# A macaron block (FFN, gated linear attention, FFN): the gated attention output goes back to another buffer, its split parts lie dense per head, and the last pass has its own order of work

### What is the reference?

```python
x = x + 0.5 * ffn(layernorm(x), w_gate, w_up, w_down)   # x: (4, 256, 512)
x = x + attn(layernorm(x), Wq, Wk, Wv, Wo, Wg, Win, dt_bias, A_log_bias, gnorm_w)
x = x + 0.5 * ffn(layernorm(x), w_gate, w_up, w_down)   # the same weights again
# attn: 32 query heads, 8 kv heads, head size 128, chunks of 128 tokens
...
y = (y_intra + y_inter).reshape(B, L, H, D).transpose(0, 2, 1, 3)
rms = jnp.sqrt(jnp.mean(jnp.square(y), axis=-1, keepdims=True) + RMS_EPS)
y = y / rms * gnorm_w
gate = (hidden_states @ Wg.T).reshape(B, L, H, D)
y = y * (gate * jax.nn.sigmoid(gate))      # "z" in the kernel
return y.reshape(B, L, H * D) @ Wo.T
# ffn: weights rounded to -1, 0, 1 times a scale; (x Wg) * (x Wu), then the down product
```

### Which lines change?

- z's tile comes back from DRAM into its own slot of `z` (4 slots) instead of into `z_t_lo`; the block transposes are staged in the memory of `z_t_lo` instead of `z_t_hi`.
- `z_t_hi` and `z_t_lo` are laid out head by head, 128 tokens side by side in each, where before the four heads of a token lay side by side. The write of the low part becomes four VectorE instructions, one for each head. The block transpose writes its tile with each block's 32 tokens of one head side by side.
- The tanh of a gate, which writes a slot of z, waits for the low part of the tile four before it (before: for its block transpose).
- The last pass has lists of its own (`LAST`) for all engines, with four gate products of the second FFN ahead of its main loop instead of two, and the FFN's weights (`ternary`) are loaded in three steps of that list.

```diff
@@ -189,7 +189,7 @@
 GATE_AHEAD = FT - (NT - HEADSTART)
 GATE_LEAD = 4
-EARLY_GATES = 2
+EARLY_GATES = 4
 LATER_GATES = {1: 7, 2: 8, 4: 9, 5: 10}
@@ -354,7 +354,7 @@
         pe.wait_ge(self.norm.lo_done.sem, self.norm.lo_done.now(0, HEADSTART))
-        self.product(pe, 0, 0, i, self.gate_bank[i], self.gate_ready)
+        self.product(pe, 0, 0, i, (self.gate_bank + self.down_bank)[i], self.gate_ready)
@@ -939,35 +939,52 @@
 def steps(text):
-    return [(s[0], int(s[1:].rstrip("+-")), s[-1] if s[-1] in "+-" else "") for s in text.split()]
+    return [(s[0], int(s[1:].rstrip("+")), s.endswith("+")) for s in text.split()]
...
 ORDER = {
     "tensor": steps(
         "S1 G2 S2 Y0 S3 R7 S4 Y1 G3 R8 Y2 S5 R9 G4 Y3 O0 O1 S6 S7 G5 Y4 G6 G7 R0+ S8 S9 O2 Y5 R1+ S10 R2+ O3 "
-        "S11 Y6 R3+ O4 Y7 N0- N1- G0+ R4+ O5 N2- N3- R5+ O6 F0- F1- R6+ G1+ O7 S0+"),
+        "S11 Y6 R3+ O4 Y7 G0+ R4+ O5 R5+ O6 R6+ G1+ O7 S0+"),
     "scalar": steps(
-        "K8 G4 W0+ K9 Y3 E6 E7 G5 Y4 W1+ T2 G6 E8 W2+ R0+ E9 G7 E10 T3 Y5 E11 R1+ T4 K0+ Y6 K1+ R2+ T5 E0+ Y7 "
-        "N0- N1- R3+ G0+ K2+ T6 N2- N3- R4+ K3+ R5+ K4+ T7 K5+ R6+ G1+ E1+ W3+ E2+ E3+ G2+ Y0+ R7+ E4+ Y1+ "
-        "K6+ E5+ G3+ R8+ K7+ T0+ Y2+ R9+ T1+"),
+        "K8 G4 W0+ K9 Y3 E6 E7 G5 Y4 W1+ T2 G6 E8 W2+ R0+ E9 E10 T3 G7 Y5 E11 R1+ T4 K0+ Y6 K1+ R2+ T5 E0+ Y7 "
+        "R3+ G0+ K2+ T6 R4+ K3+ R5+ K4+ T7 K5+ R6+ G1+ E1+ W3+ E2+ E3+ G2+ Y0+ R7+ E4+ Y1+ K6+ E5+ G3+ R8+ "
+        "K7+ T0+ Y2+ R9+ T1+"),
     "vector": steps(
-        "A6 P4 C7 Y1 Z1 A7 L6 P5 T0 L7 C8 G3 A8 T1 C9 G4 Y2 A9 L8 L9 Z2 X0 B0- X1 B1- P6 Y3 G5 Z3 P7 W1+ T2 "
-        "G6 Y4 P8 C0+ P9 Z4 T3 G7 X2 B2- P10 C1+ Y5 A0+ Z5 A1+ T4 P11 L0+ X3 B3- Y6 C2+ L1+ A2+ Z6 N0- T5 X4 "
-        "N1- C3+ G0+ Y7 L2+ Z7 N2- N3- D0- T6 D1- A3+ C4+ X5 D2- D3- L3+ A4+ C5+ X6 A5+ T7 L4+ L5+ G1+ X7 P0+ "
-        "C6+ P1+ P2+ P3+ G2+ Y0+ Z0+"),
+        "A6 P4 C7 Y1 Z1 A7 L6 P5 T0 L7 C8 G3 A8 T1 C9 G4 Y2 A9 L8 L9 Z2 X0 X1 P6 Y3 G5 Z3 P7 W1+ T2 G6 Y4 P8 "
+        "C0+ P9 Z4 T3 G7 X2 P10 C1+ Y5 A0+ Z5 A1+ T4 P11 L0+ X3 Y6 C2+ L1+ A2+ Z6 T5 X4 C3+ G0+ Y7 L2+ Z7 T6 "
+        "A3+ C4+ X5 L3+ A4+ C5+ X6 A5+ T7 L4+ L5+ G1+ X7 P0+ C6+ P1+ P2+ P3+ G2+ Y0+ Z0+"),
     "gpsimd": steps(
-        "W3 Y0 M3 Y1 R7 R8 Y2 R9 M4 Y3 M5 W0+ M6 Y4 M7 W2+ R0+ Y5 N0- N1- R1+ Y6 N2- N3- M0+ R2+ Y7 R3+ R4+ "
-        "R5+ R6+ M1+ M2+"),
+        "W3 Y0 M3 Y1 R7 R8 Y2 R9 M4 Y3 M5 W0+ M6 Y4 M7 W2+ R0+ Y5 R1+ Y6 M0+ R2+ Y7 R3+ R4+ R5+ R6+ M1+ M2+"),
     "sync": steps(
-        "R1 Z0 R2 T0 K0+ Z1 T1 G0+ Q0+ Z2 R3 T2 Z3 T3 Z4 R0+ T4 F0- Z5 T5 O0+ Z6 V0+ T6 Z7 T7"),
+        "R1 Z0 R2 T0 K0+ Z1 T1 G0+ Q0+ Z2 R3 T2 Z3 T3 Z4 R0+ T4 Z5 T5 O0+ Z6 V0+ T6 Z7 T7"),
+}
+LAST = {
+    "tensor": steps(
+        "S1 G2 S2 Y0 S3 R7 Y1 S4 G3 R8 S5 Y2 R9 G4 Y3 O0 S6 S7 O1 Y4 S8 G5 S9 S10 Y5 O2 S11 Y6 O3 N0 G6 Y7 N1 "
+        "N2 G7 N3 O4 O5 F0 F1 F2 O6 O7 F3"),
+    "scalar": steps(
+        "G4 K8 Y3 K9 E6 E7 E8 E9 T2 Y4 E10 G5 Y5 T3 E11 Y6 T4 G6 N0 N1 N2 Y7 T5 G7 N3 T6 T7"),
+    "vector": steps(
+        "A6 P4 C7 Y1 L6 Z1 A7 G3 C8 L7 A8 T0 P5 C9 Y2 G4 A9 T1 L8 L9 Z2 X0 B0 P6 Y3 P7 P8 Z3 T2 X1 P9 P10 Y4 "
+        "G5 Z4 T3 X2 B1 P11 N0 Y5 B2 Z5 N1 X3 N2 B3 T4 D0 D1 N3 G6 Y6 T5 G7 Y7 D2 D3 Z6 X4 X5 Z7 T6 T7 X6 X7"),
+    "gpsimd": steps(
+        "W3 Y0 M3 Y1 R7 R8 Y2 R9 M4 Y3 N0 M5 M6 M7 Y4 Y5 N1 N2 N3 Y6 Y7"),
+    "sync": steps(
+        "R1 Z0 T0 Z1 R2 T1 R3 F0 Z2 T2 Z3 T3 Z4 T4 F1 Z5 T5 F2 Z6 T6 Z7 T7"),
 }
@@ -981,11 +998,8 @@
         yield what, n, 0
     for g in range(KVH):
-        for what, n, when in ORDER[engine]:
-            if when == "+" and g + 1 < KVH:
-                yield what, n, g + 1
-            elif not when or when == "-" and g + 1 == KVH:
-                yield what, n, g
+        for what, n, ahead in (ORDER if g + 1 < KVH else LAST)[engine]:
+            yield what, n, g + ahead
@@ -1042,8 +1056,8 @@
     rot_a, rot_b = sb("rot_cos", [P, 2, HALF]), sb("rot_sin", [P, 2, HALF])
     z = sb("z", [P, 4, REP, D])
-    (z_hi, z_blocks), (z_lo, z_t) = (both(n, [P, NZ, P, REP], f"{n}_f32") for n in ("z_t_hi", "z_t_lo"))
-    z_blocks, z_t = ([a[:, n, :, :].rearrange("p t h -> p (t h)") for n in range(NZ)] for a in (z_blocks, z_t))
+    z_hi, (z_lo, z_blocks) = sb("z_t_hi", [P, NZ, REP, P], F32R), both("z_t_lo", [P, NZ, REP, P], "z_blocks")
+    z_blocks = [z_blocks[:, n, :, :].rearrange("p h t -> p (h t)") for n in range(NZ)]
@@ -1088,6 +1102,15 @@
         m = g * NT + n
         return m % NZ, m // NZ + 1
+
+    def z_flat(n):
+        return z[:, n % 4, :, :].rearrange("p h d -> p (h d)")
+
+    def landed(n):
+        return z_flat(n).rearrange("p (i h a) -> p h i a", i=NSQ, h=REP)
+
+    def by_head(part):
+        return part.rearrange("p h (i a) -> p h i a", i=NSQ)
@@ -1143,7 +1166,9 @@
             elif what == "F":
                 until(sp, rot_ready, g + 1, 0)
-                sp.dma_start(q[0][:, :, :].rearrange("p a b -> p (a b)"), ternary[0]).then_inc(q_loaded[0], 16)
+                for name in ("", "g", "kgo")[n]:
+                    until(sp, lo_done[name], g + 1, 0)
+                sp.dma_start(q[n][:, :, :].rearrange("p a b -> p (a b)"), ternary[n]).then_inc(q_loaded[n], 16)
             elif what == "Z":
@@ -1152,7 +1177,7 @@
                 sp.wait_ge(z_written[slot], 16 * use)
                 for j in range(NSQ):
-                    sp.dma_start(z_t[slot][j * SQ:(j + 1) * SQ, :].rearrange("c (i n) -> c i n", i=NSQ),
+                    sp.dma_start(z_flat(n)[j * SQ:(j + 1) * SQ, :].rearrange("c (i n) -> c i n", i=NSQ),
                                  z_dram[slot, :, j * P:(j + 1) * P].rearrange("(i c) n -> c i n", i=NSQ)
@@ -1160,11 +1185,6 @@
                              g_dram[g * REP:(g + 1) * REP, n * L:(n + 1) * L].partition_broadcast(P)
                              ).then_inc(ld_rows[n % 2].sem, 16)
-
-        for name in "kgo":
-            until(sp, lo_done[name], KVH, 0)
-        for m in range(1, 3):
-            sp.dma_start(q[m][:, :, :].rearrange("p a b -> p (a b)"), ternary[m]).then_inc(q_loaded[m], 16)
@@ -1242,7 +1262,7 @@
                 m = mul_at("G", g, n)
                 act.wait_ge(mul_ready.sem, m + 1)
-                until(act, blocks_done, g, n - 3)
+                until(act, zlo_done, g, n - 3)
                 act.activation(z[:, n % 4, :, :].rearrange("p h e -> p (h e)"), mul_bank[m % 2][:, :], ACT.Tanh,
@@ -1255,9 +1275,10 @@
                 slot, use = z_slot(g, n)
                 act.wait_ge(z_read[slot], 16 * NSQ * use)
-                act.activation(z_hi[:, slot, :, :].rearrange("p t h -> p (t h)"), z_t[slot], ACT.Copy,
+                act.activation(by_head(z_hi[:, slot, :, :]), landed(n), ACT.Copy,
                                scale=gnorm[:, 0:1]).then_inc(zhi_done.sem, 1)
             elif what == "N":
+                until(act, y_ready, g, NT)
                 head.hi(act, n, n)
@@ -1310,15 +1331,17 @@
                 until(dve, z_done, g, n + 1)
                 slot_free(dve, g, n)
-                dve.transpose(out=z_blocks[slot].rearrange("p (j a h) -> p j h a", j=NSQ, h=REP),
+                dve.transpose(out=z_blocks[slot].rearrange("p (j h a) -> p j h a", j=NSQ, h=REP),
                               in_=z[:, n % 4, :, :].rearrange("p h (j c) -> p j h c", j=NSQ)).then_inc(blocks_done.sem, 1)
             elif what == "T":
                 slot, _ = z_slot(g, n)
                 until(dve, zhi_done, g, n + 1)
-                dve.scalar_tensor_tensor(out=z_lo[:, slot, :, :].rearrange("p t h -> p (t h)"), in0=z_t[slot],
-                                         scalar=gnorm[:, 0:1],
-                                         in1=z_hi[:, slot, :, :].rearrange("p t h -> p (t h)").bitcast(F32),
-                                         op0=ALU.mult, op1=ALU.subtract).then_inc(zlo_done.sem, 1)
+                for h in range(REP):
+                    head_columns = lambda part: part[:, slot, h, :].rearrange("p (i a) -> p i a", i=NSQ)
+                    last = dve.scalar_tensor_tensor(out=head_columns(z_lo), in0=landed(n)[:, h, :, :],
+                                                    scalar=gnorm[:, 0:1], in1=head_columns(z_hi).bitcast(F32),
+                                                    op0=ALU.mult, op1=ALU.subtract)
+                last.then_inc(zlo_done.sem, 1)
             elif what == "X":
@@ -1330,6 +1353,7 @@
                 head.normalize(dve, n, n, 0)
             elif what == "D":
+                until(dve, y_ready, g, NT)
                 head.lo(dve, n, n)
@@ -1405,7 +1429,7 @@
                 until(pe, zlo_done, g, n + 1)
                 slot, _ = z_slot(g, n)
-                three_pass(mul_bank[m % 2][:, :], lambda h: (z_hi[:, slot, :, h], z_lo[:, slot, :, h]),
+                three_pass(mul_bank[m % 2][:, :], lambda h: (z_hi[:, slot, h, :], z_lo[:, slot, h, :]),
                            lambda h: [a[:, h, :] for a in w["o"]], range(REP)).then_inc(mul_ready.sem, 1)
@@ -1413,7 +1437,8 @@
             elif what == "F":
```

(22 more changed lines are left out.)

### What does the profiler show before the change?

How to read it: one execution, slowest core, us unless ns; L and a number is a source line. 1 busy time by engine, 2 the same in 40 slices (tenths; PEclk the granted TensorE clock), 3 DMA queues, 4 the chain that set the end, 5 groups by cost and what they waited for, 6 DMA issues and landing times.

```text
span 1051.5 us, 15829 instructions
## 1 busy us (share of the span) xinstructions
PE 1034.9 (98%) x5042; PEld 816.4 (78%) x5042; DVE 669.0 (64%) x1387; ACT 560.3 (53%) x1476; POOL 432.6 (41%) x399
## 2 busy tenths in 40 slices
PE   7999999999999999999999999999999999799998
PEld 5444568888988888888889898888888988754444
DVE  6864631477768677776777686777677768644211
ACT  6644124576656656655665675666567465314310
POOL 1444100465445435535444663555355354204320
PEclk9999999999999999999999999999999999989999
DMA  9311043424415342441623344152343323330001
GB/s 371 156 76 65 0 150 95 141 60 151 135 46 175 77 140 69 144 140 41 190 71 131 75 139 138 56 181 74 122 133 99 130 57 89 121 130 1 0 21 60
DMA packets 82888, 111.74 MB, mean 106 GB/s; under 512 B 7264, under 2 KB 65376, under 8 KB 78720
## 3 DMA queue, kind: packets, MB, share of 16 engines
q1 hardware_dynamic: 82816, 110.85, 32.7%
HBM read 83.30 MB, written 27.53 MB: 105 GB/s over the span
## 4 chain that ended last, share of the span: by engine, by line
PE 95%; DVE 2%; DMA 2%; issue 1%; SPq 0%; ACT 0%; DVEq 0%; ACTq 0%
PE bank_u L1341 34%; PE bank_t L1341 20%; PE bank_g L1397 8%; PE bank_d L553 7%; PE bank_u L348 7%; PE bank_d L1341 6%; PE bank_g L348 6%; PE bank_g L856 4%; PE bank_d L348 2%; DMA raw<-in_w_gate 1%; PE bank_t L162 1%; DMA z_blocks<-z_t_hi_f 0%; PE bank_u L875 0%; DVE xn_ffn L153 0%; DVE wq_lo L1269 0%
## 5 line engine op out<-in xcount | busy, mean ns | idle before, releaser
L1180 POOL TENSOR_TENSOR rot_sin<-rot_sin,rotary_and_mask 128x512 f32<-128x512 f32 x80 | 109.0, 1363 | 127.5 <-ACT rot_sin L1214 127.5
L1290 DVE SCALAR_TENSOR_TENSOR prob<-bank_d,stats,prob 128x128 f32<-128x128 f32 x384 | 107.1, 342 | 55.0 <-PE bank_d L1341 48.1
L1341 PE MATMUL bank_u<-wo_hi,z_t_hi 128*128 128x512 f32 x256 | 105.9, 414 | 1.9 <-DVE z_t_lo L1318 1.9
L1341 PE MATMUL bank_u<-wo_lo,z_t_hi 128*128 128x512 f32 x256 | 103.1, 403 | 0.0
L1341 PE MATMUL bank_u<-wo_hi,z_t_lo 128*128 128x512 f32 x256 | 102.7, 401 | 0.0
L1341 PE MATMUL bank_u<-wg_hi,ax_hi 128*128 128x512 f32 x256 | 101.8, 398 | 0.0
L1341 PE MATMUL bank_t<-ax_hi,wq_hi 128*128 128x512 f32 x256 | 100.4, 392 | 0.1
L1341 PE MATMUL bank_u<-wg_hi,ax_lo 128*128 128x512 f32 x256 | 99.8, 390 | 0.0
L1341 PE MATMUL bank_t<-ax_hi,wq_lo 128*128 128x512 f32 x256 | 99.8, 390 | 0.0
L1341 PE MATMUL bank_u<-wg_lo,ax_hi 128*128 128x512 f32 x256 | 99.7, 389 | 0.0
L1341 PE MATMUL bank_t<-ax_lo,wq_hi 128*128 128x512 f32 x256 | 99.7, 389 | 0.0
(11 more groups left out here) (161 smaller groups left out, 2498.1 us busy)
## 6 DMA issues: line engine op xcount, KB each, us to landing
g_rows<-g_rows_dram SPq DMA_DIRECT2D x32, 512.0 KB, 5.9
z_blocks<-z_t_hi_f SPq DMA_DIRECT2D x64, 256.0 KB, 2.1
z_t_lo_f<-z_blocks SPq DMA_DIRECT2D x256, 64.0 KB, 2.1
raw_qo<-in_w_q SPq DMA_DIRECT2D x8, 1024.0 KB, 7.0
raw_g<-in_w_g SPq DMA_DIRECT2D x8, 1024.0 KB, 5.0
raw_qo<-in_w_o SPq DMA_DIRECT2D x8, 1024.0 KB, 4.9
ternary<-q SPq DMA_DIRECT2D x3, 1408.0 KB, 4.8
q<-ternary SPq DMA_DIRECT2D x3, 1408.0 KB, 6.4
```

Of the source, the lines that this page charges most:

```text
L1180: pool.tensor_tensor(rot_b[:, n % 2, :], rot_b[:, n % 2, :], sin, ALU.mult).then_inc(sin_done.sem, 1)
L1290: last = dve.scalar_tensor_tensor(out=p, in0=s_bank[n % 2][:, h * P:(h + 1) * P], scalar=dt(g, 2 * b + kc, h), in1=p, op0=ALU.mult, op1=AL ...
L1341: last = pe.matmul(out, a(k)[i], b(k)[j], start=k == k_range[0] and n == 0, stop=k == k_range[-1] and n == 2)
```

### What were the times without the change?

| | us |
|---|---|
| median of 3 runs | 1051.86 (1051.5 to 1054.16) |
| the profiled execution, its own time | 1053.42 |
| its span from first to last instruction | 1051.5 |
| TensorE matmuls busy in it | 1034.9 (98%) |
| VectorE busy | 669.0 (64%) |
| ScalarE busy | 560.3 (53%) |
| GpSimd busy | 432.6 (41%) |
| mean granted TensorE clock | 0.994 of full |

### What was expected?

TensorE was taken to bound the kernel, its matmuls busy 98% of the span. The terms -6 (output projections), -7 (hole) and +0.5 (later tanh) gave about 1039 us, 8 times in 10 between 1034 and 1046.

### Faster or slower?

Run time went down by 0.93%.

| | before | after |
|---|---|---|
| median, us | 1051.88 (1051.5 to 1054.16, 4 runs) | 1042.67 (1040.52 to 1044.22, 4 runs) |
| ratio | | 0.9907, 95% interval 0.9882 to 0.9931 |
| the profiled execution, its own time and its span, us | 1053.42, 1051.5 | 1040.52, 1038.6 |
| TensorE matmuls busy, us | 1034.9 | 1024.6 |
| VectorE busy, us | 669.0 | 690.1 |

The change makes the kernel 9.2 us faster. The two traces stand 12.9 us apart, because the profiled execution of before was one of its longer ones and that of after the shortest of its four. The traces show where time goes; how much is taken from the medians.

The account below looks back on a forecast made before the run.

Parts of the forecast that it names:

- output projections: Dense stationary operands bring an output projection's twelve matmuls from 2.82 to 2.72 us: 0.10 us times 64 products, 6 us won.
- the hole: End of the attention, 900 to 930 us: 7.7 us idle TensorE plus 3 to 4 us low clock; 7 of those 11 won.
- later tanh: A gate's tanh now waits for the low part; its product's bank is wanted some 7 us later: 0.5 us lost, all passes.
- the clock's part: In the hole, granted clock of 0.76 and 0.73 in the last two stretches costs at most another 3 to 4 us.
- the extra gates: Last pass: two more gate products, 1.7 us each in the chain, put FFN work behind the last z tiles.
- The earlier weight loads: Last pass: with the gate products and later transposes, they put FFN work behind the last z tiles; no separate size.
- the chain of z's last tiles: End of the attention: transpose, DRAM and back, split stay as they are; the last two output projections still wait.
- The low part: Four VectorE instructions, 1.12 us instead of 0.785: 0.34 us times 64, 21 us more on VectorE, hardly showing.
- The strongest rival: Longer VectorE chain and later tanh hold a bank: TensorE waits 2.5 us in each of 7 passes, 1057 us; slower given 0.04.

### Why was the prediction right, and where a term was off?

The forecast was 1039 us (1034 to 1046), from 6 us won in the output projections, 7 us in the hole (the idle time of TensorE at the end of the attention), and 0.5 us lost by a later tanh; measured were 1042.67 us, from 1051.88. That is inside the range, 3.7 us above the likeliest value, and nearly all of it comes from one term, the hole.

**The main cause is the read of the stationary operand, and it was sized right.** It gives 6 to 7 of the 9.2 us. Forecast: the twelve matmuls of an output projection, read dense, take 2.72 us instead of 2.82, 64 times. Measured: 2.72 us in the trace after; and the kernel before with only that read made dense, all else untouched (it then multiplies the wrong elements), took 1045.0 us against 1051.7, 6.7 us less. The other way round, the changed kernel with only that read at the old stride took 1051.2 us, 8.6 more. The new storage alone, with the old last pass, took 1045.7 us against 1051.8, 6.1 less. The step in the trace is plain: weight loads of 190 ns instead of 311, matmuls that start every 0.227 us instead of every 0.235. TensorE was busy all the time in the middle passes, so 8 ns on each of 768 matmuls reach the end undiminished. The Trainium skill, "SBUF — State Buffer", section "Door 1: The DMA port swizzle", says that SBUF has lines of 16 bytes, that accesses to the same line run at full bandwidth, and that each access which crosses to a new line pays a penalty. The elements of one head lay exactly 16 bytes apart in the interleaved parts, so each access went to a new line, and the 311 against 190 ns agree. The Trainium skill gives there 4 fp32 elements as how far one can stride for free; at exactly that stride the load here was not free, and the measurement decides.

**The term for the hole was too large: 7 us forecast, 3.1 measured.** The new last pass alone, on the old storage, took 1048.7 us against 1051.8. The reasoning counted 7.7 idle us and 3 to 4 us of low clock and gave the change 7 of those 11. Two things were wrong with it. First, the clock's part was read from one execution, with a mean clock of 0.994 and a span of 1051.5 us, while 13 others of the same kernel had 0.994 to 0.998 and spanned 1048.1 to 1052.4 us, seven of them under 1050. In the traces the clock in the hole doesn't go with the waits. From 900 to 930 us, before (7.7 us of waits in the last pass), with the new storage alone (9.2 us) and with the new last pass alone (4.5 us), the granted clock third from the end:

```profile
900.00:930.00 30.00, 22.31 (x94) 18.82 (x93) 19.35 (x43) 9.30 (x36) 6.49 (x14) 0.83 0.41 130
900.00:930.00 30.00, 22.52 (x107) 16.02 (x108) 17.29 (x45) 6.79 (x21) 4.22 (x10) 0.94 0.49 179
900.00:930.00 30.00, 26.52 (x129) 21.63 (x128) 18.96 (x40) 6.95 (x18) 4.69 (x9) 1.00 0.47 159
```

The first and the third of these traces stand 6.6 us apart, which looks like the 7 us forecast; but the first was 1.5 us above the median of its kernel and the third the shortest of ten, 1.8 us below. The medians are 3.1 us apart, as much as the idle time that went (7.7 to 4.5 us), and nothing clear of noise is left in them for the clock. Secondly, the waits were in part not filled but exchanged. The layer norm's transposes no longer hold TensorE up (5.8 us of waits before), but VectorE's work on z's tiles and on a part of q now does: 4.9 us are left of 7.7. The chain ahead of the longest wait after shows why (start us, us, what):

```profile
896.72 5.02 DMA z_by_blocks<-z_blocks
...
903.08 1.95 DMA z<-z_by_blocks
...
908.77 1.20 DVE xT_lo_ffn L174 x2
909.97 0.63 DVE z_blocks L1334
...
910.62 2.00 DMA z_by_blocks<-z_blocks
...
913.95 2.01 DMA z<-z_by_blocks
...
916.74 1.15 DVE z_t_lo L1341 x4
```

Tile 5's write to DRAM takes 5.02 us, with a load of 1.4 MB of FFN weights issued 2.5 us ahead of it (before, the write behind the first such load took 5.14 us); tile 6's needs 2.00. Tile 6's block transpose stands in VectorE's list behind the split of tile 5, the last steps of tile 7 and two steps of the FFN's norm (1.20 us), and its whole way through DRAM and the split starts only then: from 909.97 to 917.9 us. Of the extra gates only the third filled anything: with two early gate products instead of four the wait for this tile was 3.9 us instead of 2.2 in the trace, and the median 1.1 us higher. The earlier weight loads won nothing behind the attention: from the last matmul of the last output projection to the last matmul of the kernel it is 112.4 us before, and 112.4 us in the changed kernel with two early gates. How the other 2 us split among the new lists no run shows. That the chain of z's last tiles would stay, and that the last output projections would still wait, was forecast rightly; what it leaves was undervalued.

**VectorE got more work, and it hardly showed.** The low part was forecast at 0.34 us more a tile and came to 0.66 (1.44 against 0.785 us): undisturbed the four pieces take 1.14 us, as forecast from a like group, but in the middle passes 17 of the 216 pieces take over 1.2 us instead of 0.34, and why no run shows. That the block transpose would get faster (1111 to 706 ns) was missed altogether, and gives 0.40 us a tile back. In the middle passes (230 to 830 us) VectorE rose from 440 to 465 busy us of 600, and TensorE waited 0.5 us there, as much as was booked for the later tanh. The faster transpose and the longer low part together don't show in the time: without both, the dense read alone gave 6.7 us, with both the new storage gave 6.1. Whether the longer low part alone would have cost something is open.

**The strongest rival was that the later tanh and the longer low part hold a bank in every pass, for 1057 us.** It didn't happen: in the middle passes of the changed kernel TensorE waits for a late low part once, 0.4 us. It was no empty threat, though. With the parts stored interleaved at the end of the same chain, the high part took 1.22 us instead of 0.72 and the low part 1.82 instead of 1.44, TensorE lost 0.6 to 0.9 us at two output projections of each pass, and the kernel took 1064.4 us, slower than before the change.

### What carries over to other kernels?

If TensorE is busy all the time, compare the start-to-start time of like matmuls whose stationary operands have different strides: 0.227 against 0.235 us is 6 us in 768 of them, and it can be tested alone by reading other columns that lie side by side. Where an order has to be made by a write anyway, choose the write that is dense where it lands; here the same permutation cost 0.72 us written dense and 1.22 us written at every fourth element. Size a hole by what the new order leaves waiting, and not by the idle time of one traced execution: follow the chain of the last tiles through the new lists first, and take what the clock costs from several executions.

### What did the runs show of the hardware that was not expected?

- A stride of 16 bytes slowed the three engines that were seen with and without it: in reading, TensorE's weight load of 128x128 32-bit elements took 311 ns instead of 190; in writing, VectorE's block transpose of 128x512 took 1111 instead of 706 ns, and ScalarE's copy of 128x512 1224 instead of 721 ns.
- The weight load overlaps the matmul before it, and 120 ns more of it cost the matmuls only 8 ns. What makes these 8 ns out of the 120 no run here shows.
- A 256 KB write of a z tile takes 2.0 us at best and 2.1 to 2.2 at the median, but 19 to 23 of the 64 in each trace took over 2.3 us, up to 5.8. The one that was issued 1.6 to 2.9 us behind a load of 1.4 MB of weights took 4.8 to 5.8 us in each of the eight traces.
